# A depthwise convolution's output buffer as a ring of four channel pairs, with earlier first loads and a second pixel order in DRAM

## The diff under test

The two biases are loaded at the start of the kernel, into buffers that last through both stages. In the last strip of the first stage (16 sets, `m` from 0) the first three composites are loaded at `m` 1 and the first two groups of `hidden` at `m` 5 and 9; both came after the last set but one. What waited for every store of the first stage now waits for those that a load needs. `g` has the same size and is a ring of four channel pairs. Each channel is stored by itself after its gelu, with one direct put and two transfers. Odd channels stay in their own order of pixels in DRAM, and the third stage reads even and odd channels with separate transfers of 64 partitions. In ScalarE's loop the next group's pixels are issued ahead of a group's third channel and the next composites ahead of its fourth; both were issued after the first composite copy of the group.

```diff
-        def all_stored(eng):
+        def composites_stored(eng):
             for k in range(E_SLOTS):
                 eng.wait_ge(e_stored[k], DMA * len(range(k, 2 * PARTS * PAIRS, E_SLOTS)))
-            for done in piece_stored:
+        def h_stored_to(eng, c):
+            for k in range(2):
+                eng.wait_ge(h_stored[k], DMA * PIECES * len(range(k, STRIPS - 2, 2)))
+            for done in piece_stored[0:-(-c * PIECES // C)]:
                 eng.wait_ge(done, DMA)
...
             load(1)
+            load_biases(sp)
...
-                    if a == sets_total - 2:
+                    if u == STRIPS - 1 and m == 1:
                         sp.wait_ge(x_hi, CUTS * STRIPS)
                         sp.wait_ge(x_lo, CUTS * STRIPS)
+                        for k in range(E_SLOTS):
+                            sp.wait_ge(e_stored[k], DMA * len(range(k, 2 * PAIRS, E_SLOTS)))
+                        load_e, load_h = first_loads
+                        for k in range(3):
+                            load_e(sp, k)
+                    if u == STRIPS - 1 and m in (5, 9):
                         sp.wait_ge(mm_done, (STRIPS - 1) * SETS)
                         for k in range(2):
                             sp.wait_ge(h_stored[k], DMA * PIECES * len(range(k, STRIPS - 2, 2)))
                         sp.wait_ge(piece_stored[0], DMA)
-                        for k in range(E_SLOTS):
-                            sp.wait_ge(e_stored[k], DMA * len(range(k, 2 * PAIRS, E_SLOTS)))
-                        first_loads(sp)
+                        load_h(sp, (5, 9).index(m))
...
-    G_STORES = ((0, slice(0, late), slice(0, late), 1),
-                (0, slice(FIRST_PX + DIRECT, PX), slice(FIRST_PX + DIRECT, PX), 0),
-                (1, slice(PX - 2 * late, PX - late), slice(0, late), 1),
-                (1, slice(PX - late + DIRECT, PX), slice(FIRST_PX + DIRECT, 2 * late), 0),
-                (1, slice(0, PX - 2 * late), slice(2 * late, PX), 1))
+    SHIFT = PX - 2 * late
+    G_STORES = (((slice(0, late), 1), (slice(FIRST_PX + DIRECT, PX), 0)),
+                ((slice(0, PX - late), 1), (slice(PX - late + DIRECT, PX), 0)))
     FIRST_DIRECT = (FIRST_PX, PX - late)
-    G_DMAS = len(G_STORES)
+    G_DMAS = 4
+    G_PAIRS = 4
...
-        g = n.sbuf("g", [128, 2, GRP, TY, TX])
+        g = n.sbuf("g", [128, G_PAIRS, 2, TY, TX])
...
-        def first_loads(sp):
-            load_h(sp, 0)
-            load_e(sp, 0)
-            for t, src in ((b_in, b_in_r), (b_dw, b_dw_r)):
-                sp.dma_start(t[:], src.to_broadcast([128, C])).then_inc(b_loaded, DMA)
-            load_e(sp, 1)
-            load_e(sp, 2)
-            load_h(sp, 1)
         def on_sync(sp):
-            def store_g(k):
-                for j in range(GRP):
-                    sp.wait_ge(g_done, k * GRP + j + 1)
-                    f, c = divmod(k * GRP + j, 128)
+            def store_g(p):
+                for parity in range(2):
+                    sp.wait_ge(g_done, 2 * p + parity + 1)
+                    f, c = divmod(2 * p + parity, 128)
+                    first = FIRST_DIRECT[parity]
                     sp.dma_start(direct[c:c + 1, f].rearrange("o l t c -> o l (t c)"),
-                                 g[FIRST_DIRECT[j % 2]:FIRST_DIRECT[j % 2] + DIRECT, k % 2, j, 0:BY].rearrange("l t c -> l (t c)")
-                                 ).then_inc(direct_put[k % 2], DMA)
-                for parity, parts, px, t0 in G_STORES:
-                    sp.dma_start(g_dram[k * GRP:(k + 1) * GRP, px, :].rearrange("(i o) p t -> o p i t", o=2)[parity],
-                                 g[parts, k % 2, parity::2, t0:t0 + BY].rearrange("p i t c -> p i (t c)")
-                                 ).then_inc(g_stored[k % 2], DMA)
+                                 g[first:first + DIRECT, p % G_PAIRS, parity, 0:BY].rearrange("l t c -> l (t c)")
+                                 ).then_inc(direct_put[p % G_PAIRS], DMA)
+                    for parts, t0 in G_STORES[parity]:
+                        sp.dma_start(g_dram[2 * p + parity, parts, :],
+                                     g[parts, p % G_PAIRS, parity, t0:t0 + BY].rearrange("p t c -> p (t c)")
+                                     ).then_inc(g_stored[p % G_PAIRS], DMA)
             def load_g(i):
                 wait(sp, y_done, DIRECT + (i - SLOTS + 1) * LOAD if i >= SLOTS else 0)
                 px = (DIRECT + i * LOAD + FIRST_PX) % PX
-                if i == LOADS - 1:
-                    for l in range(LOAD):
-                        for f in range(KH):
-                            sp.dma_start(graw[:, i % SLOTS, f, l].rearrange("p t c -> p (t c)"),
-                                         g_dram[f * 128:(f + 1) * 128, px + l, :]).then_inc(last_loaded[l], DMA)
-                    return
                 for f in range(KH):
-                    sp.dma_start(graw[:, i % SLOTS, f].rearrange("p l t c -> p l (t c)"),
-                                 g_dram[f * 128:(f + 1) * 128, px:px + LOAD, :]).then_inc(gelu_loaded[i % SLOTS], DMA)
+                    for parity in range(2):
+                        at = (px + parity * SHIFT) % PX
+                        chans = g_dram[f * 128:(f + 1) * 128].rearrange("(i o) p t -> o i p t", o=2)[parity]
+                        dst = graw[parity:128:2, i % SLOTS, f]
+                        if i < LOADS - 1:
+                            sp.dma_start(dst.rearrange("p l t c -> p l (t c)"), chans[:, at:at + LOAD, :]
+                                         ).then_inc(gelu_loaded[i % SLOTS], DMA)
+                            continue
+                        for l in range(LOAD):
+                            sp.dma_start(dst[:, l].rearrange("p t c -> p (t c)"), chans[:, at + l, :]
+                                         ).then_inc(last_loaded[l], DMA)
...
-            sp.dma_start(w[:], w_out_t.rearrange("(f p) d -> p f d", p=128)).then_inc(w_loaded, DMA)
-            sp.dma_start(bias[:], b_out_c).then_inc(w_loaded, DMA)
-            for k in range(GROUPS):
-                store_g(k)
+            composites_stored, h_stored_to, tables_used, all_done = before
+            composites_stored(sp)
+            h_stored_to(sp, C)
+            for p in range(C // 2):
+                store_g(p)
+                if p == 3:
+                    sp.dma_start(w[:], w_out_t.rearrange("(f p) d -> p f d", p=128)).then_inc(w_loaded, DMA)
+                    sp.dma_start(bias[:], b_out_c).then_inc(w_loaded, DMA)
             for sem in g_stored:
-                sp.wait_ge(sem, G_DMAS * DMA * GROUPS // 2)
+                sp.wait_ge(sem, G_DMAS * DMA * C // 2 // G_PAIRS)
             for sem in direct_put:
-                sp.wait_ge(sem, GRP * DMA * GROUPS // 2)
+                sp.wait_ge(sem, 2 * DMA * C // 2 // G_PAIRS)
...
-                    all_stored(act)
                     load_h(act, 2)
             act.wait_ge(b_loaded, 2 * DMA)
             for c in range(C):
                 k, j = divmod(c, GRP)
+                if c == 0:
+                    composites_stored(act)
+                    load_e(act, E_SLOTS)
+                if j == 2 and k + H_SLOTS < GROUPS:
+                    if k == 0 or (k + H_SLOTS) % 8 == 0:
+                        h_stored_to(act, (k + H_SLOTS) // 8 * 8 * GRP + 8 * GRP)
+                    load_h(act, k + H_SLOTS)
+                if j == 3 and k + E_SLOTS + 1 < GROUPS:
+                    load_e(act, k + E_SLOTS + 1)
                 if k + AHEAD < GROUPS:
                     composite_hi(k + AHEAD, j % 2, 1 - j // 2)
-                if j == 0:
-                    if k + H_SLOTS < GROUPS:
-                        load_h(act, k + H_SLOTS)
-                    if k == 0:
-                        load_e(act, E_SLOTS)
-                    if k + E_SLOTS + 1 < GROUPS:
-                        load_e(act, k + E_SLOTS + 1)
-                    wait(act, g_stored[k % 2], G_DMAS * DMA * (k // 2))
-                    wait(act, direct_put[k % 2], GRP * DMA * (k // 2))
+                if c % 2 == 0:
+                    wait(act, g_stored[c // 2 % G_PAIRS], G_DMAS * DMA * (c // 2 // G_PAIRS))
+                    wait(act, direct_put[c // 2 % G_PAIRS], 2 * DMA * (c // 2 // G_PAIRS))
                 act.wait_ge(mm_done, c + 2 - c % 2)
-                act.activation(g[:, k % 2, j],
+                act.activation(g[:, c // 2 % G_PAIRS, c % 2],
...
+        b_in, b_dw = (sems.enter_context(nc.sbuf_tensor(name, [128, C], F32)) for name in ("b_in", "b_dw"))
+        b_loaded = sems.enter_context(nc.semaphore("b_loaded"))
+        def load_biases(sp):
+            for t, src in ((b_in, b_in_r), (b_dw, b_dw_r)):
+                sp.dma_start(t[:], src.to_broadcast([128, C])).then_inc(b_loaded, DMA)
```

(34 more changed lines are left out.)

## The computation

```python
B, D, H, W = 8, 64, 256, 256;  C = 4 * D;  P = 8
x = conv1x1(x, w_in) + b_in                       # 64 -> 256 channels
xp = x.reshape(B, C, H // P, P, W // P, P).transpose(0, 1, 2, 4, 3, 5)
xp = irfft2(rfft2(xp) * fft_filter, s=(P, P))     # each 8x8 patch, one filter per channel
x = xp.transpose(0, 1, 2, 4, 3, 5).reshape(B, C, H, W)
x = depthwise_conv(x, w_dw, 7x7, 'SAME') + b_dw
x = gelu(x)
y = conv1x1(x, w_out) + b_out                     # 256 -> 64 channels, all float32
```

## Where the time went without the edit

| | |
|---|---|
| time, median of 3 runs (lowest to highest) | 1333.17 us (1327.76 to 1334.8) |
| the profiled execution: its own time, its span | 1338.09 us, 1336.3 us |
| spans of the 8 cores | 1320.6 to 1336.3 us |
| busy: PE, DVE, ACT | 1159.9, 928.8, 738.3 us |
| third stage, 1061 to 1336 us: PE busy, DMA share | 204.74 us, 0.91 |
| of it 1085 to 1300 us: DMA share, rate | 1.00, 320 GB/s |
| composites issued on ScalarE's queue: KB, median time to landing | 196.0, 11.3 us |
| `hidden` issued on ScalarE's queue: KB, median time to landing | 960.0, 10.7 us |
| `direct` put: KB, median time to landing | 33.0, 5.3 us |

### Profiler output for the unedited kernel

How to read it: one execution, slowest core, us unless ns; L and a number is a source line. 1 busy time by engine, 2 the same in 40 slices (tenths; PEclk the granted TensorE clock), 3 DMA queues, 4 the chain that set the end, 5 groups by cost and what they waited for, 6 DMA issues and landing times.

```text
span 1336.3 us, 31452 instructions; the slowest of 8 cores (1320.6 to 1336.3 us)
## 1 busy us (share of the span) xinstructions
PE 1159.9 (87%) x13072; PEld 1039.2 (78%) x13072; DVE 928.8 (70%) x1279; ACT 738.3 (55%) x1006; POOL 27.3 (2%) x77
## 2 busy tenths in 40 slices
PE   2988988899966999999999999999999787777776
PEld 2988988899856999999999999999998743333332
DVE  4757666576746777676666667676676489888887
ACT  2655555555634555455445445544554388777775
POOL 0000000000020000000000000000000000000000
PEclk9988998989987999999999999999999999999999
DMA  8499799899986788787777778777888499999993
GB/s 184 113 273 298 211 253 302 215 281 268 281 232 176 226 237 238 224 231 225 221 217 237 219 218 235 227 214 206 232 237 210 124 313 322 316 314 320 321 324 89
DMA packets 249332, 320.24 MB, mean 240 GB/s; under 512 B 15116, under 2 KB 195942, under 8 KB 242150
## 3 DMA queue, kind: packets, MB, share of 16 engines
q1 hardware_dynamic: 235382, 245.02, 64.3%
q10 hardware_dynamic: 13808, 73.20, 19.3%
HBM read 156.42 MB, written 153.09 MB: 232 GB/s over the span
## 4 chain that ended last, share of the span: by engine, by line
DMA 32%; PE 31%; DVE 12%; SPq 9%; issue 8%; ACT 7%; ACTq 0%; DVEq 0%
DMA gelu<-sp_g 19%; PE out_ps L625 13%; SPq L565 6%; DMA y<-h_last 5%; PE in_tp L291 5%; DMA hidden<-in_h_first 3%; PE out_ps L671 3%; DVE h_last L821 3%; PE in_psx L264 3%; DVE out_graw L818 3%; ACT sp_g L721 3%; PE in_psx L265 2%; ACT sp_ehi L689 2%; ACT out_ghi L738 1%; PE in_tp L284 1%
## 5 line engine op out<-in xcount | busy, mean ns | idle before, releaser
L625 PE MATMUL out_ps<-sp_hi,sp_ehi 64*128 64x272 f32 (+8 forms) x3072 | 468.8, 299 | 50.7 <-DVE sp_lo L808 50.1
L625 PE MATMUL out_ps<-sp_lo,sp_ehi 64*128 64x272 f32 (+9 forms) x3072 | 464.1, 295 | 0.0
L625 PE MATMUL out_ps<-sp_hi,sp_elo 64*128 64x272 f32 (+9 forms) x3072 | 463.0, 295 | 0.0
L721 ACT ACTIVATE sp_g<-out_ps,sp_b_dw 128x561 f32<-128x561 f32 x256 | 186.5, 730 | 320.3 <-DMA gelu<-sp_g 202.5
L625 PEld LDWEIGHTS out_ps<-sp_hi,sp_ehi 64*128 64x128 f32 (+1 forms) x3072 | 302.0, 180 | 57.3 <-DVE sp_lo L808 33.1
L625 PEld LDWEIGHTS out_ps<-sp_hi,sp_elo 64*128 64x128 f32 (+1 forms) x3072 | 303.1, 180 | 0.0
L625 PEld LDWEIGHTS out_ps<-sp_lo,sp_ehi 64*128 64x128 f32 (+1 forms) x3072 | 303.0, 180 | 0.0
L775 DVE TENSOR_TENSOR sp_elo<-sp_eraw,sp_ehi 64x448 fp32r<-64x448 f32 (+1 forms) x256 | 144.1, 564 | 122.5 <-ACT sp_ehi L689 117.9
L671 PE MATMUL out_ps<-out_ghi,out_w_parts 128*64 128x512 f32 x512 | 169.1, 412 | 62.6 <-DVE out_graw L818 50.1
L264 PE MATMUL in_psx<-in_w_hi,in_xsplit 128*128 128x256 f32 x512 | 144.2, 310 | 40.3 <-DVE in_xsplit L377 16.9
L671 PEld LDWEIGHTS out_ps<-out_ghi,out_w_parts 128*64 128x64 f32 x512 | 63.0, 139 | 143.1 <-DVE out_graw L818 94.1
(11 more groups left out here) (58 smaller groups left out, 1204.1 us busy)
## 6 DMA issues: line engine op xcount, KB each, us to landing
out_graw<-gelu SPq DMA_DIRECT2D x54, 1056.0 KB, 13.8
sp_h<-hidden ACTq DMA_DIRECT2D x41, 960.0 KB, 10.7
hidden<-in_h_first SPq DMA_DIRECT2D x64, 512.0 KB, 5.2
hidden<-h_last SPq DMA_DIRECT2D x56, 512.0 KB, 6.7
gelu<-sp_g SPq DMA_DIRECT2D x64, 363.0 KB
gelu<-sp_g SPq DMA_DIRECT2D x64, 330.0 KB
sp_h_third<-hidden ACTq DMA_DIRECT2D x21, 960.0 KB, 10.6
in_xs<-x SPq DMA_DIRECT2D x32, 512.0 KB, 8.5
```

Of the source, the lines that this page charges most:

```text
L625: return pe.matmul(bank[0:rows * BLK_X, r0 + down - t0:r1 + down - t0, 0:cols], real(weights[:, at * BLK_X:(at + rows) * BLK_X]), real(v[p ...
L721: act.activation(g[:, k % 2, j], ps[:, c % BUFS, AT[c % 2]:AT[c % 2] + TY * TROW].rearrange("p (t c) -> p t c", c=TROW)[:, :, 0:TX], ACT.G ...
```

## On the chip

New time over old: 0.9698, so faster.

| | before | after |
|---|---|---|
| time, us | 1330.5 (median of 4) | 1289.3 (1289.18 and 1289.48) |
| ratio to before, 95% interval | | 0.9698 (0.9645 to 0.9752) |
| end of the 15th strip's evictions, median of 8 cores | 369.1 | 366.4 |
| last strip's evictions | 15.5 | 21.7 |
| start of the last eviction copy to first matmul of the second stage | 22.9 | 9.0 |

The lower rows are us from the profiled executions, spans 1336.3 (before) and 1287.5 (after, whose own time is 1289.48), read core by core from the first and last start of the lines concerned, good to 0.1 us. Two of four executions after ran with one die at a lower clock (1320.5 and 1326.1 us; with them the median is 1305.0) and are left out of time and ratio, as is one such execution in each of five experiments.

What follows compares the result with a forecast made beforehand. The second stage was taken as bound by TensorE's matmul pace (598 us), the third by DMA. 1333 - 15 (border) - 40 (stalls) - 3 (third stage) = 1275 us, with a little kept back 1278 us, range 1258 to 1304.

Steps and rivals of the forecast that it cites:

- 51 us of stalls, of which 40 can be taken: Second stage: TensorE's 9216 matmuls need 598 us undisturbed but take 649; 40 of the 51 us were to be won.
- A pair's store has three further pairs to land: Second stage, gelu buffer: a pair's store gets about 14 us to land, where a group's had about 9 us.
- The forecast's 9 and 14 us: Second stage: time for a store to land, four channels (about 9 us) before, three further pairs (about 14 us) after.
- The loads no longer stop ScalarE: Second stage: loads at a group's head made gelus wait 55.9 us more behind VectorE; moved, they would not.
- The fear that composites, issued four channels ahead, land too late: Second stage: composites issued about 9.4 us ahead of use land in 11.3 us; the gelu behind has a pair's slack.
- 15 us at the border: Between first and second stage: earlier biases, composites and pixels take 15 us off TensorE's 23.9 us standstill.
- 3 us at the start of the third stage: Entry to the third stage: the smaller last store brings that stage some 3 us forward.
- The third stage left as it is: Third stage: DMA share 1.00, same bytes in twice the transfers; no change taken, only a little kept back for half-width loads.
- The rival, SyncE's queue too full for twelve issues per four channels: Second stage: three more issues per four channels add 113 us to 598, time about 1381 us; slower had chance 0.06.

## Afterwards

### Why the prediction was right in direction and 11 us too low

Forecast were 1278 us (1258 to 1304); the kernel took 1289.3 us instead of 1330.5. The main cause is the one named: ScalarE's wait for the gelu stores went away, and with it all stalls of TensorE that show as gaps in the second stage, 642.1 to 614.4 us by the median core. Of the 41 us the new rule of storing is worth some 30 (with it put back, stores at the group's end and one wait per group, and the rest changed, the kernel took 1319.4 us) and the earlier first loads some 11 (with them put back late, and the rest changed, 1300.9 us).

- **"51 us of stalls, of which 40 can be taken": the stall was right, its size was not.** The stage without stalls was put at 598 us, from 308 matmuls in a window of 20 us. A matmul's record is about 0.29 us long and the next starts some 0.065 us later, so that count takes in matmuls that only reach into the window; 304 start in it, which is a pace of 606 us. Nor was the pace of that window kept up: after the change the stage took 613.9 to 615.0 us on every core, without a gap between the records. That is no floor either, as with the wait for stores put back to once per group the same matmuls took 609.8 us; the difference is pauses of under 0.1 us where a group's second pair begins, which the overlapping records hide. On the core that the forecast read, 648.5 became 613.9 us, 34.6 us and not 40; that core was among the longest in this stage, and the median core gave 27.7. The Trainium skill says in "Trainium Kernel Development and Optimization", section Performance Expectations, that matmul busy time is a bad metric for how close a kernel is to roofline, because matmuls are pipelined. The trace agrees: on that core busy time left 27.4 us idle of 649 before, and 34.6 us were won.
- **"A pair's store has three further pairs to land": sufficient, but not necessary.** Two things changed together, when stores leave and how long the buffer waits for them. With the wait put back to once per group the second stage took 609.8 us; with the stores put back to the group's end, 614.8 us; with both put back, 637.5 us. Only together do they stall. From a group's last gelu to the landing of its stores it took 13.0 us (median) with both put back and 14.9 us in the kernel before, where 12.3 us pass until the first gelu of the group after next wants the buffer. With the stores early it took 5.7 us, which is soon enough for either wait; with the stores late and the wait by pairs it took 12.6 to 14.3 us, but a pair has 17.2 us. The forecast's 9 and 14 us for these two times left out that ScalarE copies and waits for TensorE in any case before the next gelu.
- **"The loads no longer stop ScalarE": true, and without an effect that shows in the time.** With the loads back at the head of the group the changed kernel took 1290.5 us; with them moved alone, the kernel before kept its time (ratio 1.000, 0.993 to 1.007). The fear that composites, issued four channels ahead, land too late did not come true.
- **"15 us at the border": the gap shrank by 13.9 us (22.9 to 9.0 us from the last copy to the first matmul), but a new wait took part of it.** The early loads stand in SyncE's queue ahead of composite stores, whose staging buffers came free later, and the last strip of the first stage grew from 15.5 to 21.7 us; with the first loads put back it took 15.5 us again. What is left is 9.6 us in the start of the second stage by the median core, and 11.5 us in the time.
- **"3 us at the start of the third stage": not there.** From the last matmul of the second stage to the first of the third it took 7.6 us before and 8.2 after.
- **The third stage left as it is: right.** Twice the loads at half the partitions and half the size (528 KB) left it at 265.7 us against 267.3. The Trainium skill, "DMA: Bandwidth & Descriptors", section Rules for kernel authors, calls splitting a transfer into partition halves not worth it, since both use the same 16 engines; the trace agrees that it brought nothing, and shows that it cost nothing here.
- **The rival, SyncE's queue too full for twelve issues per four channels: did not happen.** A pair's six issues take 3.2 us of its 4.8 us.

### What to carry to other kernels

When a buffer's reuse stalls, compare the time from the last write to the landing of the store with the time until the reuse (here 14.9 us against 12.3): starting the store earlier and waiting in finer steps both work, and one of them may be enough. A wait in an in-order queue holds up all that stands behind it, here input copies for later groups, so look in the chain for what comes right after the wait. Take an engine's pace from a long undisturbed stretch and from the starts of its instructions, not from what reaches into a short window, and before loads are moved earlier look at what stands behind them in their queue.

### What the runs showed of the hardware that was not expected

- On SyncE's queue two stores of 196 KB issued behind a load of 960 KB landed 9.4 and 9.9 us after their issue, where such stores took 3.6 to 6.1 us in the same strip without that load. A staging buffer's reuse waited up to 6.25 us for it. Whether the order in the queue or the traffic of the load did it was not separated.
- Held until the group's end, eight one-channel stores had landed 13.0 us (median) after the group's last gelu and five stores of two channels 14.9 us; sent off channel by channel, the last landed 5.7 us after it.
- A gelu behind a wait for stores that had long landed started 426 ns after the last matmul of its pair had started, and without that wait 344 ns. With one wait per group instead of one per pair, and nothing else changed, the second stage took 609.4 to 610.3 us on all eight cores instead of 613.9 to 615.0.
